# A Mamba and mixture-of-experts layer: GpSimd's state products one unit at a time, with two of the stage's tiles given their own memory

**Trace summary.** How to read it: one execution, slowest core, us unless ns; L and a number is a source line. 1 busy time by engine, 2 the same in 40 slices (tenths; PEclk the granted TensorE clock), 3 DMA queues, 4 the chain that set the end, 5 groups by cost and what they waited for, 6 DMA issues and landing times.

```text
span 1303.6 us, 20179 instructions
## 1 busy us (share of the span) xinstructions
PE 1088.3 (83%) x5428; PEld 814.2 (62%) x5428; DVE 1177.4 (90%) x2147; ACT 1012.3 (78%) x2155; POOL 1013.2 (78%) x660
## 2 busy tenths in 40 slices
PE   4478376488998989999999999999999999988756
PEld 2367365466666666676767667666767666665644
DVE  5774899799989899999999899999999899999795
ACT  2788344479878888889888888989888897977853
POOL 1386266668888987889898998889898998978664
PEclk8567686799999999999999999999999999999977
DMA  7457723544445454555545464555545455544435
GB/s 223 145 186 217 289 89 89 179 169 149 140 131 157 122 148 131 144 149 153 143 131 158 122 163 138 143 150 143 143 133 160 129 158 142 144 130 130 127 118 181
DMA packets 87309, 195.34 MB, mean 150 GB/s; under 512 B 11216, under 2 KB 47312, under 8 KB 87120
## 3 DMA queue, kind: packets, MB, share of 16 engines
q1 hardware_dynamic: 69008, 171.18, 40.0%
q0 software_dynamic: 17904, 22.82, 10.7%
q10 hardware_dynamic: 288, 0.07, 0.0%
HBM read 171.36 MB, written 26.61 MB: 152 GB/s over the span
## 4 chain that ended last, share of the span: by engine, by line
PE 31%; DVE 19%; POOL 17%; ACT 17%; issue 13%; DMA 2%; DVEq 1%; POOLq 0%; ACTq 0%
POOL part L761 12%; DVE hb L1117 8%; ACT aexp L550 6%; PE yps L855 6%; DVE bps L1096 6%; PE bankX L1009 4%; PE bankH L975 4%; PE bankV L999 3%; PE bankG L880 2%; POOL acc L816 2%; ACT tap L610 2%; PE bankV L880 2%; PE bankG L890 1%; ACT L550 1%; PE bankX L940 1%
## 5 line engine op out<-in xcount | busy, mean ns | idle before, releaser
L761 POOL TENSOR_TENSOR part<-hb,bcr 128x1024 f32<-128x1024 f32 x256 | 631.1, 2472 | 150.4 <-DVE hb L1117 92.6
L1117 DVE TENSOR_TENSOR_SCAN hb<-aexp,carry,bps 128x256 f32<-128x256 f32 x768 | 546.6, 735 | 7.0 <-ACT aexp L550 5.8
L550 ACT ACTIVATE aexp<-delta,Am 128x256 f32<-128x256 f32 x1024 | 446.5, 505 | 59.9 <-DVE hb L1117 58.4
L855 PE MATMUL yps<-idn,part 128*128 128x128 f32 x2048 | 303.8, 288 | 102.7 <-POOL part L761 102.3
L855 PEld LDWEIGHTS yps<-idn,part 128*128 128x128 f32 x2048 | 252.6, 149 | 178.4 <-POOL part L761 114.4
L1096 DVE TENSOR_TENSOR bps<-ups,bcr 128x512 f32<-128x512 f32 x512 | 346.1, 676 | 1.8 <-DMA bcr<-brows 0.7
L1117 DVE TENSOR_TENSOR_SCAN hb<-aexp,bps 128x256 f32<-128x256 f32 x256 | 168.2, 675 | 24.5 <-ACT aexp L550 22.1
L1009 PE MATMUL bankX<-w,scr 128*128 x576 | 139.1, 385 | 11.2 <-ACT scr L701 9.2
L975 PE MATMUL bankH<-w,scr 128*128 x288 | 137.5, 600 | 2.6 <-issue 2.3
L999 PE MATMUL bankV<-v,scr 128*128 x288 | 135.7, 593 | 1.9 <-DVE y L1252 1.0
L816 POOL DMA_INDIRECT acc<-scr,idx x72 | 115.9, 1610 | 19.9 <-issue 10.6
(11 more groups left out here) (178 smaller groups left out, 1702.0 us busy)
## 6 DMA issues: line engine op xcount, KB each, us to landing
bcr<-brows SPq DMA_DIRECT2D x256, 512.0 KB
w<-in_W SPq DMA_DIRECT2D x2, 4096.0 KB, 22.0
xch<-in_x SPq DMA_DIRECT2D x16, 256.0 KB, 3.8
w<-in_x SPq DMA_DIRECT2D x4, 1024.0 KB, 9.7
xt<-scr SPq DMA_DIRECT2D x16, 256.0 KB, 2.6
acc<-scr SPq DMA_DIRECT2D x16, 256.0 KB, 2.8
v<-in_V SPq DMA_DIRECT2D x1, 4096.0 KB, 16.4
acc<-mst POOLq DMA_DIRECT2D x15, 256.0 KB
```

The source lines that it names most:

```text
L550: nc.scalar.activation(aexp[:, w % EXP_SLOTS, i, :], delta[:, c % 2, e, :], ACT.Exp, scale=Am[:, e, n:n + 1]).then_inc(s_a, 1)
L761: nc.gpsimd.tensor_tensor(part[:, slot:slot + 2, :, :], hb[:, state:state + 2, :, :], bcr[:, row:row + 2, CH:2 * CH].unsqueeze(2).to_broad ...
L855: mm = pe.matmul(yps[:, s, i * P:(i + 1) * P], part[:, w % (2 * PART_PAIRS), i, s * P:(s + 1) * P], idn[:, :], start=(n == 0 and s == 0 an ...
L1117: v.tensor_tensor_scan(hb[:, w % STATE_SLOTS, i, :], aexp[:, w % EXP_SLOTS, i, :], bps[w % 2][:, i, :], first, ALU.mult, ALU.add).then_inc ...
```

**Old kernel.**

| | before |
|---|---|
| median of 3 (us) | 1305.25 |
| lowest, highest (us) | 1300.97, 1305.43 |
| profiled execution, its own time (us) | 1305.43 |
| its span in the trace (us) | 1303.6 |
| busy share VectorE | 90% |
| busy share TensorE | 83% |
| busy share ScalarE | 78% |
| busy share GpSimd | 78% |
| mean granted TensorE clock | 0.923 |

**Task.**

```python
xn = layernorm(x)
# attention's place: a selective scan (E = 512 channels, N = 16 states, 4 taps)
rn = xn * rsqrt(mean(xn * xn) + EPS) * norm_w
skip = rn @ skip_w.T
x_in = rn @ in_w.T
u = silu(conv_b + causal_conv(x_in, conv_w))
delta = softplus(u @ wd1.T @ wd2.T + wd2_b)
A = -exp(A_log); Bm = u @ wB.T; Cm = u @ wC.T
# per token l:  h = exp(delta_l * A) * h + (delta_l * u_l) * B_l ;  y_l = sum over n of h * C_l
y = (scan(...) + u * W_D) * silu(skip)
attn = xn + y @ out_w.T
# mixture of experts: the two lowest gates of 8, FFN 512
gates = softmax(xn @ Wr); scores, inds = the two smallest, scaled to sum to 1
ffn = sum over k of scores_k * ((silu(xn @ W1[inds_k]) * (xn @ V1[inds_k])) @ W2[inds_k])
out = x + attn + ffn
```

**Change tried.** GpSimd makes the parts of one unit in an instruction (128x512) in place of two units' (128x1024), 512 instructions in place of 256. It does so one unit behind the scan, and TensorE sums two units behind in place of four. The states have four slots (six before) and the parts two (four before). The memory goes to two other tiles: `xch`, the input chunk, has two buffers, so that the next load waits for the chunk two back, and the gate silu(skip) has a tile `tqO` of its own. The gate was written to `y1` before, which the step-size pieces also use, so ScalarE waited there for the output matmul of the chunk before and for `delta`; now VectorE does, ahead of its gating multiply. The tables of places and `LATER` are set anew. The arithmetic is the same. In the diff, only one entry of each table of places is shown.

```diff
--- before.py
+++ after.py
@@ -54,34 +54,34 @@
 
 B_PIECES = [("B1",), ("B2", 0), ("CV", 0), ("CW", 0), ("B2", 1), ("CV", 1), ("CW", 1), ("CV", 2), ("CW", 2), ("CV", 3), ("CW", 3), ("X2",), ("B3",), ("B4", 0), ("B4", 1), ("SP", 0), ("SP", 1), ("DL",)]
 B_PLACES = {
...
-    "other": [4, 6, 7, 7, 12, 12, 12, 14, 14, 16, 16, 18, 21, 24, 24, 24, 27, 27],
+    "other": [3, 6, 7, 7, 12, 12, 12, 14, 14, 17, 17, 18, 22, 24, 24, 24, 27, 27],
 }
 FFN_TILES = {c: {2: 4, 3: 5, 4: 5, 5: 5, 14: 5}.get(c, 6) for c in range(2, 15)}
 ROUNDS, ROUND = 8, TOPK * TT // 8
 O_PIECES = [("O2", 0), ("O2", 1), ("O1",), ("O3", 0), ("O3", 1)]
 O_PLACES = {
...
-    "other": [3, 3, 4, 15, 19],
+    "other": [1, 1, 3, 14, 19],
 }
 F_PLACES = {
...
-    "six": [0, 0, 5, 7, 8, 9, 10, 15, 15, 17, 17, 19, 26, 26, 28, 29, 29, 31],
+    "six": [0, 0, 4, 7, 8, 9, 11, 14, 14, 17, 17, 20, 26, 27, 28, 29, 29, 30],
 }
 RA_PLACES = [29, 29, 29, 30, 30, 30]
 LAST_GATE = (25, 27)
 DVE_CONV = (0, 2)
-EXP_SLOTS, STATE_SLOTS, PART_PAIRS, ROW_PAIRS = 4, 6, 2, 4
+EXP_SLOTS, STATE_SLOTS, PART_SLOTS, ROW_PAIRS = 4, 4, 2, 4
 UNITS = CHUNKS * 2 * N
-EXP_AHEAD, PART_LAG, SUM_LAG = 2, 2, 4
+EXP_AHEAD, PART_LAG, SUM_LAG = 2, 1, 2
 DVE_DELTA = (2,)
 FIRST_FFN, LAST_FFN = min(FFN_TILES), max(FFN_TILES)
 assert sum(FFN_TILES.values()) == JT
@@ -145,11 +145,11 @@
 
 
 LATER = {
-    "PE": {"M": 3, "B5": 4},
-    "ACT": {"B4": 1, "SP": 1, "O2": 1, "B3": 2, "X2": 1, "B5": 2, "D": 6, "B2": 1},
-    "DVE": {"FA": 1, "FB": 1, "X2": 4, "O1": 1, "O2": 5, "DL": 6},
-    "POOL": {"FC": 2, "O3": 6, "CW": 1, "CV": 2, "D": 6, "O2": 2, "DL": 2, "RES": 3, "O1": 6, "U": 1},
-    "SP": {"B3": 3, "R": 2, "B1": 2, "D": 3, "MF": 2, "FC": 5, "FA": 6, "B5": 3},
+    "PE": {"M": 3, "B5": 3},
+    "ACT": {"B4": 1, "SP": 1, "O2": 1, "B3": 2, "X2": 1, "B5": 1, "D": 1, "B2": 1},
+    "DVE": {"FA": 1, "FB": 1, "X2": 2, "O1": 1, "O2": 3, "DL": 3},
+    "POOL": {"FC": 2, "O3": 6, "CW": 1, "CV": 2, "MF": 1, "D": 5, "O2": 1, "DL": 2, "FA": 2, "RES": 6, "O1": 1, "R": 1},
+    "SP": {"B3": 4, "R": 1, "B1": 3, "D": 4, "MF": 5, "FC": 4, "FA": 5},
 }
 
 
@@ -267,21 +267,22 @@
         whole = sb("whole", [P, TOPK * TT], I32)
         te = sb("te", [1, JT], I32)
 
-        xch = sb("xch", [P, SUB, D])
+        xch = sb("xch", [P, 2, SUB, D])
         rnT = sb("rnT", [P, 2, KD, CH])
         xin = sb("xin", [P, KE, TAPS - 1 + CH])
         dg = sb("dg", [P, KE, P])
         tap = sb("tap", [P, TAPS - 1, CH])
-        y1 = sb("y1", [P, KE, CH])
+        tqO = sb("tqO", [P, 2, 2, CH])
         x2 = sb("x2", [P, 2, KE, CH])
         delta = sb("delta", [P, 2, KE, CH])
         yT = sb("yT", [P, SUB, E])
+        y1 = sb("y1", [P, KE, CH])
         dtT = sb("dtT", [P, CH])
         carry = sb("carry", [P, 2, N, 2])
         aexp = sb("aexp", [P, EXP_SLOTS, 2, CH])
         bcr = sb("bcr", [P, 2 * ROW_PAIRS, 2 * CH])
         hb = sb("hb", [P, STATE_SLOTS, 2, CH])
-        part = sb("part", [P, 2 * PART_PAIRS, 2, CH])
+        part = sb("part", [P, PART_SLOTS, 2, CH])
 
         scr = sb("scr", [P, 4 * D + 3 * FF + KD * 2 * P])
         mst = sb("mst", [P, 2, D])
@@ -428,15 +429,15 @@
 
             def load_chunk(c):
 
-                if c >= 1:
-                    wait_full(sp, "G", ("B1", 0, c - 1))
-                sp.dma_start(xch[:, :, :], x_rows[c * CH:(c + 1) * CH, :].rearrange("(s p) d -> p s d", p=P)).then_inc(ld_xch[c % 2], 16)
+                if c >= 2:
+                    wait_full(sp, "G", ("B1", 0, c - 2))
+                sp.dma_start(xch[:, c % 2, :, :], x_rows[c * CH:(c + 1) * CH, :].rearrange("(s p) d -> p s d", p=P)).then_inc(ld_xch[c % 2], 16)
 
             def load_rows(k):
 
                 c, q, n = unit(2 * k)
                 if k >= ROW_PAIRS:
-                    sp.wait_ge(s_part, k - ROW_PAIRS + 1)
+                    sp.wait_ge(s_part, 2 * (k - ROW_PAIRS) + 2)
                 if q == 0 and n == 0:
                     sp.wait_ge(brow_w, 32 * (c + 1))
                 sp.dma_start(bcr[:, k % ROW_PAIRS * 2:k % ROW_PAIRS * 2 + 2, :],
@@ -573,7 +574,7 @@
                     act.wait_ge(ld_xch[c % 2], 16 * (c // 2 + 1))
                     for s in range(SUB):
                         t = SUB * c + s
-                        nc.scalar.activation(xch[:, s, :], xch[:, s, :], ACT.Identity,
+                        nc.scalar.activation(xch[:, c % 2, s, :], xch[:, c % 2, s, :], ACT.Identity,
                                              bias=nm2[:, t:t + 1], scale=s2[:, t:t + 1]).then_inc(z_done, 1)
                     wait_full(act, "G", piece)
                     if c >= 2:
@@ -651,9 +652,8 @@
                     b = "GV"[q]
                     wait_full(act, b, piece)
                     if c >= 1:
-                        wait_full(act, "V", ("O3", 1, c - 1))
-                    act.wait_ge(dlt, min(c + 2, CHUNKS))
-                    nc.scalar.activation(y1[:, 2 * q:2 * q + 2, :], bank[b][:, :].rearrange("p (k t) -> p k t", k=2),
+                        wait_taken(act, "HV"[q], ("O1", 0, c - 1))
+                    nc.scalar.activation(tqO[:, q, :, :], bank[b][:, :].rearrange("p (k t) -> p k t", k=2),
                                          ACT.Silu).then_inc(free[b], 1)
                 elif kind == "O3":
                     s, c = piece[1], piece[2]
@@ -753,13 +753,12 @@
             pool.wait_ge(aprep, 1)
             nc.gpsimd.tensor_scalar(Am[:, :, :], Am[:, :, :], -1.0, 1.0, ALU.mult, ALU.mult).then_inc(wprep, 1)
 
-            def parts(k):
-
-                pool.wait_ge(s_scan, 4 * k + 4)
-                at_least(pool, s_sum, 2 * (k - PART_PAIRS) + 2)
-                slot, state, row = (2 * k % n for n in (2 * PART_PAIRS, STATE_SLOTS, 2 * ROW_PAIRS))
-                nc.gpsimd.tensor_tensor(part[:, slot:slot + 2, :, :], hb[:, state:state + 2, :, :],
-                                        bcr[:, row:row + 2, CH:2 * CH].unsqueeze(2).to_broadcast([P, 2, 2, CH]),
+            def parts(w):
+
+                pool.wait_ge(s_scan, 2 * w + 2)
+                at_least(pool, s_sum, w - PART_SLOTS + 1)
+                nc.gpsimd.tensor_tensor(part[:, w % PART_SLOTS, :, :], hb[:, w % STATE_SLOTS, :, :],
+                                        bcr[:, w % (2 * ROW_PAIRS), CH:2 * CH].unsqueeze(1).to_broadcast([P, 2, CH]),
                                         ALU.mult).then_inc(s_part, 1)
 
             def gather(j):
@@ -830,12 +829,12 @@
                 do(piece)
             at = places_of("POOL")
             for w in range(UNITS):
-                if w >= PART_LAG and w % 2 == 0:
-                    parts((w - PART_LAG) // 2)
+                if w >= PART_LAG:
+                    parts(w - PART_LAG)
                 for piece in at[w]:
                     do(piece)
-            for w in range(UNITS - PART_LAG, UNITS, 2):
-                parts(w // 2)
+            for w in range(UNITS - PART_LAG, UNITS):
+                parts(w)
             for piece in epilogue():
                 do(piece)
 
@@ -849,10 +848,10 @@
                 c, q, n = unit(w)
                 if n == 0:
                     at_least(pe, y_taken, w // N)
-                pe.wait_ge(s_part, w // 2 + 1)
+                pe.wait_ge(s_part, w + 1)
                 for s in range(SUB):
                     for i in range(2):
-                        mm = pe.matmul(yps[:, s, i * P:(i + 1) * P], part[:, w % (2 * PART_PAIRS), i, s * P:(s + 1) * P], idn[:, :],
+                        mm = pe.matmul(yps[:, s, i * P:(i + 1) * P], part[:, w % PART_SLOTS, i, s * P:(s + 1) * P], idn[:, :],
                                        start=(n == 0 and s == 0 and i == 0), stop=(n == N - 1 and s == SUB - 1 and i == 1),
                                        is_transpose=True, skip_group_check=True)
                 mm.then_inc(s_sum, 1)
@@ -866,7 +865,7 @@
                         pe.wait_ge(z_done, SUB * c + s + 1)
                         for k in range(KD):
                             mm = pe.transpose(bank["G"][:, k * CH + s * P:k * CH + (s + 1) * P],
-                                              xch[:, s, k * P:(k + 1) * P], idn[:, :])
+                                              xch[:, c % 2, s, k * P:(k + 1) * P], idn[:, :])
                     mm.then_inc(full["G"], 1)
                 elif kind == "B2" or kind == "O2":
                     q, c = piece[1], piece[2]
@@ -1047,7 +1046,7 @@
                     elif t == t0 or t % 8 == 0:
                         dve.wait_ge(ld_x[t // 8], 16)
                     at_least(dve, bst, 2 * t - 2)
-                    v.bn_stats(st6[:, t % 2, :], xch[:, t, :] if g == 0 else xall[:, t, :]).then_inc(bst, 1)
+                    v.bn_stats(st6[:, t % 2, :], xch[:, 0, t, :] if g == 0 else xall[:, t, :]).then_inc(bst, 1)
                     dve.wait_ge(bst, 2 * t + 1)
                     v.bn_aggr(mv[:, t, :], st6[:, t % 2, :]).then_inc(bst, 1)
                 dve.wait_ge(bst, 2 * t1)
@@ -1108,7 +1107,7 @@
                 c, q, n = unit(w)
```

(21 more changed lines are left out.)

**Forecast.** The prediction took VectorE to set the pace in the middle, with GpSimd rising level with it. A loss of 13 us there plus 4 before and after, less 3 returned, made 14 us: 1319 us, range 1296 to 1345.

**Outcome.** The edit cost 4.0% of the run time.

| | before | after |
|---|---|---|
| median (us) | 1303.74 | 1354.63 |
| lowest to highest (us) | 1300.97 to 1305.43 | 1352.24 to 1358.64 |
| span of the profiled execution (us) | 1303.6 | 1350.8 |
| ratio, 95% interval | | 1.0395 [1.0371, 1.0418] |

The changed kernel is slower by 3.95%, about 51 us. Its page gives this first part and these groups (busy us, mean ns of one, idle before and its main releaser); they answer to the earlier trace rows, and the part above them has each engine's busy us, its share of the span and its instructions.

What follows compares the result with a forecast made beforehand.

Steps and rivals of the forecast that it cites:

- VectorE's own work: Middle of the kernel: VectorE sets the pace, busy 76.3 and 74.8 us of 80, and the change moves nothing off it.
- The cost of smaller GpSimd instructions: GpSimd's parts: about 1271 ns for 512 columns, two costing 187 ns more than one of 1024; 48 us over 256 pairs.
- GpSimd drawn level with VectorE: Middle of the kernel: 3.5 us more per 80 us stretch lifts GpSimd to 74.5 to 75.9 us, level with VectorE.
- The loss of slack: Middle, 880 us: three engines at about 95% with half the slack pass bursts on; 1.5%, 13 us lost.
- The stages before and after: Stages before and after the middle: 4 us added to the time.
- The gate tile and input buffer: ScalarE and the queue: waits removed, at most VectorE's 27.9 us of waits for exponentials, counted as 3 us returned.
- The direction: Whole kernel: slower, chance 0.63, against 0.22 faster and 0.15 within 0.5%.

**Why the prediction was wrong.**

The change made the kernel 3.95% slower (1354.63 us for 1303.74); the prediction was 1319 us, slower, with 1345 as its upper bound. The main cause is the loss of slack in the loop between GpSimd, which makes a unit's part, and TensorE, which sums it in order: a lag of two units in place of four, and two part slots in place of four. Under the old order of pieces the two took the kernel with single-unit parts from 1311.9 to 1453.0 us, and the new order returned 98 us of these 141. What it did not make up for came out as waits of VectorE behind the expert matmuls, 81.1 us for 32.6.

- **VectorE's own work: right.** It was to stay, and did (1177.4 to 1176.3 us busy), and VectorE hardly waited for state slots (3.3 us with four slots, 2.2 us with six).
- **The cost of smaller GpSimd instructions: right.** The line through 729 ns for 256 columns and 2355 ns for 1024 gave 1271 ns for 512 columns; the median was 1276 ns. GpSimd's busy time rose by 41 us, forecast 48. By the Trainium skill, page "GPSIMD Engine Reference", section "Elementwise — side-by-side cycle accounting", a two-input operation takes about 2.6 cycles an element at 1.2 GHz, an estimate of 2.17 ns; the line's slope of 2.12 ns a column agrees.
- **GpSimd drawn level with VectorE: wrong.** It was to be busy 74.5 to 75.9 us in an 80 us stretch and was so 70.6 and 69.1 us. With the smaller instructions alone, and as much GpSimd work (1053.7 us), it was busy 865.8 of the 976.0 us of chunks 2 to 14, 89%, and VectorE 93%; the kernel took 1311.9 us, ratio 1.0043. So the instructions are worth some 6 of the 51 us, net of the parts being made a little sooner (17 us lost in chunks 2 to 14, 10 gained outside them).
- **The loss of slack, sized with the load at 1.5% of 880 us or 13 us: the step that failed.** The 1.5% was worked out from nothing in the rows, and it covered the part slots and not the lag of TensorE's sums. Chunks 2 to 14, where the middle lies, grew by 61.5 us. Four slots put back into the changed kernel (with `xch` single) gave 1333.0 us: the slots are worth some 22 us, with GpSimd's waits for sums at 2.5 us for 105.2. The lag was the larger danger. Under the old order of pieces it alone took the kernel with single-unit parts from 1311.9 to 1443.0 us, as TensorE stood 207.6 us (47.9 before it) at sums whose parts were not made, with expert matmuls behind them.
- **The stages before and after, put at 4 us more: wrong in sign.** The time ahead of chunk 2 fell by 9.4 us and that from chunk 15 on by 4.9.
- **How the loss divides.** By ratios, and step by step from the kernel before: single units 0.4 points, the lag of two 10.2, two slots 0.7, gate tile, buffer and state slots 0.1 less, the new tables 7.2 less; that is the 3.95. The prices depend on the order of the steps: under the new tables the slots cost 1.8 points (1.0395 less 1.0211), and the new tables put alone into the kernel before cost 5.4. With four slots and the new tables a lag of four took 1360.7 us and one of two 1333.0. So the lag and the tables have a price only together: what they, the gate tile and the state slots leave is 1.7 points (1.0211 less 1.0043), and how the 1.7 divide stays open.
- **The gate tile and input buffer, credited with 3 us of VectorE's waits for exponentials: not borne out.** That wait went from 27.9 to 20.3 us over the whole span, but in chunks 2 to 14 it rose from 4.4 to 11.1 us. Under the old tables it was 61.3 us without tile, buffer and four state slots, and 62.0 with them, and the time was the same (1453.0 us).

The direction was forecast at 0.63 and came true, but by a path that the prediction had priced at a fraction: the kernel did not slow down because GpSimd filled up.

**What to carry to other kernels.**

Between two engines that each run a fixed order, slack in instructions can be worth more than the load they share: here 141 us for the lag and the slots under one order of work, and some 6 us for the 40 us of added load. A lag that is cut without changing the order leaves the consumer standing at a result that is not made, with useful work behind it, so read the wait of the in-order consumer (here TensorE for parts) ahead of the producer's busy share. A table of places belongs to the lag that it was set with: the new one under a lag of four cost 4 to 7% here, and the old one under a lag of two 10%, so the two have to be weighed and changed together. And where a change shifts work between stages, compare stretches that hold the same work: the whole span hid 61.5 us of loss behind 14.3 of gain.

**What the runs showed of the hardware.**

TensorE lost clock at some of its waits in this loop. Between 748.0 and 753.2 us of the changed kernel, right behind a wait of 1.81 us for a part, the granted clock was 0.67, a mix of the levels of 1.2 and 2.4 GHz, with 1.00 in the 18 us before it and in the 17 us behind it. Four expert matmuls took 3.37 us there, and 1.88 us at the full clock. Four more took 3.35 us from 1140.57 us on, behind a wait of 1.79 us. It is rare and not every wait does it (behind 1.03 us of waiting at 765 us they took 1.98 us), and the mean clock of the whole kernel stayed at 0.923. The mean of these matmuls rose from 600 to 639 ns, some 11 us over the 288 of them; one group of four of the slow ones is the very first, at 252.6 us, in a stretch where the clock stood at 0.50. Where the waits were longer, it told more: with single-unit parts and the old order of pieces, a lag of two in place of four took the mean clock from 0.915 to 0.896 and TensorE's busy time from 1090.9 to 1139.9 us.

Records of GpSimd instructions that follow each other can overlap. A part is recorded from 750.51 us on while the indirect DMA before it lasts until 751.04, and it shows 1.84 us where the median is 1.28. Thus the mean of 1406 ns and the 694.2 us of the group overstate the parts, and the engine's own busy time (up 41 us) is the one to compare.
